# A one-core graph network: how the sort stage numbers the edges of a cell

## The edit

Inside a cell the edges are numbered by lane first, then by tile within the lane. A matmul with a triangular matrix over lanes now gives one offset per lane and source block for all twenty tiles; sixteen such matrices start the order at sixteen different lanes, one for each block in turn. VectorE adds the two halves of the one-hot ahead of these matmuls (ten in place of thirty wide ones), multiplies one-hot and offset for all tiles in one operation, folds the product, and adds the number of earlier tiles of the same lane with an equal key. ScalarE spreads the offset from PSUM over the twenty tiles. VectorE makes the bin values that GpSimd made. One-hot, slots and values are laid out with the tile innermost. The edge table has sixteen spare rows per lane in place of one for edges without a slot. The loops of VectorE, TensorE and ScalarE are unrolled, TensorE's attribute products have two PSUM tiles.

```diff
+TURNS = 16
+SPARES = 2 * GROUP
-    k.attr_cells = nc.dram_tensor("attr_cells", [EDGE_ROWS + P, D], F32).ap()
+    k.attr_cells = nc.dram_tensor("attr_cells", [EDGE_ROWS + SPARES * P, D], F32).ap()
...
-        hot = [piece(SPAN * HOT).rearrange("p (t b) -> p t b", t=SPAN) for _ in range(QUAD)]
-        sums = [piece(SPAN * HOT).rearrange("p (t b) -> p t b", t=SPAN) for _ in range(2)]
...
-        slot = [piece(SPAN * CELL).rearrange("p (t c) -> p t c", t=SPAN) for _ in range(2)]
-        value = [piece(2 * SPAN * CELL).rearrange("p (t f c) -> p t f c", t=SPAN, f=2) for _ in range(2)]
+        hot = [piece(SPAN * HOT).rearrange("p (b t) -> p b t", t=SPAN) for _ in range(QUAD)]
+        offset = [piece(SPAN * HOT).rearrange("p (b t) -> p b t", t=SPAN) for _ in range(2)]
+        slot = [piece(SPAN * CELL).rearrange("p (c t) -> p c t", t=SPAN) for _ in range(2)]
+        value = [piece(2 * SPAN * CELL).rearrange("p (f c t) -> p f c t", t=SPAN, f=2) for _ in range(2)]
...
-            def running(i, u):
...
-                    last = pool.tensor_tensor(target, sums[b][:, t, :], hot[u][:, t, :], ALU.add)
...
-            def values(i, u):
...
-                pool.tensor_tensor(
...
+            for turn in range(TURNS):
+                by = float(turn * (P // TURNS))
+                dve.tensor_scalar(wrap, ext, by, float(P), ALU.is_lt, ALU.mult).then_inc(order_step, 1)
+                dve.wait_ge(order_step, 3 * turn + 2)
+                dve.scalar_tensor_tensor(turned_to, ext, -by, wrap, ALU.add, ALU.add).then_inc(order_step, 1)
+                dve.wait_ge(order_step, 3 * turn + 3)
+                dve.tensor_scalar(orders[:, turn, :], turned_to[:, 0:P], turned_to[:, P:P + 1], None, ALU.is_gt
+                                  ).then_inc(order_step, 1)
+            dve.tensor_copy(lanes, k.iota1[:, 0:HOT].unsqueeze(2).to_broadcast([P, HOT, SPAN]))
+            dve.tensor_copy(slots, k.iota[:, 0:CELL].unsqueeze(2).to_broadcast([P, CELL, SPAN]))
+            dve.tensor_tensor(prior, k.iota[:, 0:SPAN].unsqueeze(1).to_broadcast([P, SPAN, SPAN]),
+                              k.iota[:, 0:SPAN].unsqueeze(2).to_broadcast([P, SPAN, SPAN]), ALU.is_lt)
...
+            def onehot(s):
+                u, at = s % QUAD, 5 * s
+                dve.tensor_scalar(keyed[u], span[u][:, 0, :], float(-P * s), None, ALU.add).then_inc(mask_step, 1)
+                dve.wait_ge(mask_step, at + 1)
+                dve.tensor_scalar(above, keyed[u], 0.5, None, ALU.is_ge).then_inc(mask_step, 1)
                 after(dve, binned, s - (QUAD - 1))
...
+                dve.tensor_tensor(hot[u], keyed[u].unsqueeze(1).to_broadcast([P, HOT, SPAN]), lanes,
+                                  ALU.is_equal).then_inc(hot_ready, 1)
+                dve.tensor_tensor(same, keyed[u].unsqueeze(1).to_broadcast([P, SPAN, SPAN]),
+                                  keyed[u].unsqueeze(2).to_broadcast([P, SPAN, SPAN]), ALU.is_equal
                                   ).then_inc(mask_step, 1)
...
-                    last = dve.scalar_tensor_tensor(junk[:, t_, :], hot[u][:, t_, :], 1.0,
-                                                    rank_bank(j)[:, at_:at_ + HOT], ALU.mult, ALU.mult,
-                                                    accum_out=rank[b][:, t_:t_ + 1])
...
+                dve.wait_ge(hot_ready, s + 1)
+                dve.tensor_tensor(fold[s % 2], hot[u][:, :, 0:SPAN // 2], hot[u][:, :, SPAN // 2:SPAN], ALU.add
+                                  ).then_inc(folded, 1)
+                dve.wait_ge(mask_step, at + 3)
+                dve.scalar_tensor_tensor(member[u], keyed[u], HOT + 0.5, above, ALU.is_le, ALU.mult
+                                         ).then_inc(mask_step, 1)
+                dve.tensor_tensor(same, same, prior, ALU.mult).then_inc(mask_step, 1)
+                dve.wait_ge(mask_step, at + 5)
+            def counted(s):
+                with nc.allow_low_precision(reason="counts up to 19"):
+                    dve.tensor_reduce(prod[:, HOT, :], same, AX.X, ALU.add).then_inc(rank_step, 1)
+            def ranks(s):
+                u, b, at = s % QUAD, s % 2, 7 * s
+                dve.wait_ge(spread, s + 1)
+                dve.tensor_copy(low16, span[u][:, 1:3, :]).then_inc(value_step, 1)
+                dve.tensor_tensor(prod[:, 0:HOT, :], hot[u], offset[b], ALU.mult).then_inc(used, 1)
+                dve.wait_ge(used, s + 1)
+                dve.tensor_tensor(prod[:, half:HOT, :], prod[:, half:HOT, :], prod[:, 0:half, :], ALU.add
+                                  ).then_inc(rank_step, 1)
+                dve.wait_ge(rank_step, at + 2)
+                for n, (lo, rows) in enumerate(((half, 26), (half + 26, 13))):
+                    dve.tensor_tensor(prod[:, lo + rows:lo + 2 * rows, :], prod[:, lo + rows:lo + 2 * rows, :],
+                                      prod[:, lo:lo + rows, :], ALU.add).then_inc(rank_step, 1)
+                    dve.wait_ge(rank_step, at + 3 + n)
+                dve.tensor_reduce(rank, prod[:, HOT - 12:HOT + 1, :].rearrange("p b t -> p t b"), AX.X, ALU.add
+                                  ).then_inc(rank_step, 1)
+                dve.wait_ge(rank_step, at + 5)
+                dve.tensor_tensor(rank, rank, span[u][:, 3, :], ALU.mult).then_inc(rank_step, 1)
+                dve.wait_ge(rank_step, at + 6)
+                dve.tensor_tensor(place[b], rank, span[u][:, 4, :], ALU.add).then_inc(rank_step, 1)
+                dve.wait_ge(rank_step, at + 7)
                 after(dve, value_done, s - 1)
...
+                dve.tensor_tensor(slot[b], place[b].unsqueeze(1).to_broadcast([P, CELL, SPAN]), slots,
                                   ALU.is_equal).then_inc(slot_ready, 1)
                 dve.scalar_tensor_tensor(at_value, place[b], float(EDGE_QUADS), span[u][:, 6, :], ALU.mult, ALU.add
                                          ).then_inc(at_step, 1)
                 dve.scalar_tensor_tensor(inside, place[b], CELL - 0.5, member[u], ALU.is_le, ALU.mult
                                          ).then_inc(at_step, 1)
...
+                dve.scalar_tensor_tensor(spilled[:, s * SPAN:(s + 1) * SPAN], place[b], CELL - 0.5,
+                                         span[u][:, 5, :], ALU.is_ge, ALU.mult)
+                first = dve.value_load(starts[0:1, s:s + 1], min_val=0, max_val=TILES - SPAN)
+                dve.wait_ge(slot_ready, s + 1)
+                dve.wait_ge(value_step, s + 1)
+                after(dve, binned, s - 1)
+                dve.tensor_tensor(value[b], slot[b].unsqueeze(1).to_broadcast([P, 2, CELL, SPAN]),
+                                  low16.unsqueeze(2).to_broadcast([P, 2, CELL, SPAN]), ALU.mult).then_inc(value_done, 1)
                 dve.wait_ge(at_step, s * 3 + 2)
...
                 dve.tensor_tensor(at_value, at_value, inside, ALU.mult).then_inc(at_step, 1)
                 dve.wait_ge(at_step, s * 3 + 3)
                 dve.wait_ge(at_added, s + 1)
...
                 window = k.edge_at[:, bass.ds(first, SPAN)]
                 dve.tensor_tensor(window, window, at_value, ALU.add).then_inc(at_added, 1)
...
+            for s in range(BLOCKS + 1):
+                if s > 0:
+                    counted(s - 1)
+                if s < BLOCKS:
+                    onehot(s)
+                if s > 0:
+                    ranks(s - 1)
+            dve.wait_ge(at_added, BLOCKS + 1)
...
-            link(dve.tensor_scalar(lost, k.edge_at[:, :], 0.0, trash, ALU.is_equal, ALU.mult))
+            spares = k.small[0][:, 32:32 + SPARES]
+            dve.scalar_tensor_tensor(spares, k.iota[:, 0:SPARES], float(P), trash.to_broadcast([P, SPARES]),
+                                     ALU.mult, ALU.add)
+            link(dve.tensor_scalar(lost, k.edge_at[:, :], 0.0, None, ALU.is_equal))
+            lost3 = lost.rearrange("p (g t) -> p g t", t=SPARES)
+            link(dve.tensor_tensor(lost3, lost3, spares.unsqueeze(1).to_broadcast([P, TILES // SPARES, SPARES]),
+                                   ALU.mult))
...
+            def totals(s):
+                pe.wait_ge(folded, s + 1)
+                after(pe, spread, s - 1)
+                for t in range(SPAN // 2):
+                    mm = pe.matmul(ps_offset[s % 2][:, 0:HOT], orders[:, s % TURNS, :], fold[s % 2][:, :, t],
+                                   start=t == 0, stop=t == SPAN // 2 - 1)
+                mm.then_inc(totalled, 1)
+            def bin_products(s):
                 pe.wait_ge(value_done, s + 1)
                 after(pe, cells_ready, s)
                 for t in range(SPAN):
...
+                    mm = pe.matmul(ps_cells[0:HOT, 0:2 * CELL].rearrange("p (f c) -> p f c", f=2),
+                                   hot[s % QUAD][:, :, t], value[s % 2][:, :, :, t], start=t == 0, stop=t == SPAN - 1)
                 mm.then_inc(binned, 1)
...
+            def attr_products(g):
+                pe.wait_ge(attr_in[g % 4], g // 4 * 16 + 16)
+                after(pe, attr_copied, g - 1)
```

(180 more changed lines are left out.)

55 lines of the change are left out of this document (13 added, 42 removed).

## The computation

```python
def layer(h, src, dst):                       # layers 1, 2 and 4
    agg = segment_sum(h[src], dst)            # mean over the degree
    return norm(relu(concat([h, agg]) @ W + b))
def edge_layer(h, e, src, dst):               # layer 3
    hidden = relu(concat([h[src], e]) @ W1 + b1)
    agg = segment_sum(hidden @ W2 + b2, dst)
    return relu(concat([h, agg]) @ W3 + b3)
```

## Baseline

| | us |
|---|---|
| median of 3 runs | 6664.48 |
| lowest, highest | 6658.02, 6675.36 |
| profiled execution, own time | 6657.93 |
| its span | 6656.3 |
| PE (TensorE) busy | 4891.2 (73%) |
| DVE (VectorE) busy | 4299.4 (65%) |
| ACT (ScalarE) busy | 2885.8 (43%) |
| POOL (GpSimd) busy | 3784.9 (57%) |

### Its profile

The page is one execution under the profiler, slowest core; times in us unless marked ns, Lnnn a source line. Parts: engine busy times, 40 slices in busy tenths (PEclk is TensorE's granted clock), DMA queues, the critical chain, the costliest instruction groups (busy, mean ns, idle before and its releaser), DMA issues. The chain is left out here.

```text
span 6656.3 us, 231972 instructions
## 1 busy us (share of the span) xinstructions
PE 4891.2 (73%) x94208; PEld 3770.7 (57%) x94208; DVE 4299.4 (65%) x9968; ACT 2885.8 (43%) x4324; POOL 3784.9 (57%) x4508
## 2 busy tenths in 40 slices
PE   1666666647777754888868888687777779988888
PEld 0444444335555543666656666566666657766776
DVE  4888888874545456554455455477778766656665
ACT  0111111125544534666655555322222268876676
POOL 1777777767877766877787787455555510000000
PEclk9666666668888876998979998788888889999999
DMA  4444444433333323444467777566666633433333
GB/s 98 150 154 154 157 154 154 154 100 130 123 130 130 128 89 97 167 151 156 145 202 249 236 246 240 195 249 254 245 246 248 226 122 142 146 126 125 120 126 102
DMA packets 493713, 1092.84 MB, mean 164 GB/s; under 512 B 256833, under 2 KB 260097, under 8 KB 492822
## 3 DMA queue, kind: packets, MB, share of 16 engines
q1 hardware_dynamic: 336100, 955.95, 41.7%
q10 hardware_dynamic: 102994, 68.66, 3.2%
q0 software_dynamic: 53728, 55.00, 2.6%
HBM read 772.53 MB, written 299.69 MB: 161 GB/s over the span
## 5 line engine op out<-in xcount | busy, mean ns | idle before, releaser
L1646 ACT CAST room<-c_ps_rows 128x768 bf16<-128x768 f32 (+1 forms) x3080 | 2333.3, 803 | 1380.3 <-PE c_ps_rows L1674 1324.9
L1525 POOL DMA_INDIRECT attr_cells<-bench,edge_at x1661 | 2047.5, 1233 | 524.9 <-issue 524.9
L1674 PE MATMUL c_ps_rows<-yw_nm,room 128*32 128x192 bf16 (+1 forms) x49000 | 1520.3, 261 | 822.1 <-DVE room L1548 718.3
L1674 PEld LDWEIGHTS c_ps_rows<-yw_nm,room 128*32 128x32 bf16 x49000 | 1014.0, 100 | 1166.9 <-DVE room L1548 545.2
L1696 PE MATMUL c_ps_sum<-room 128*128 128x192 bf16 (+1 forms) x12250 | 1535.3, 266 | 18.0 <-issue 7.2
L1696 PEld LDWEIGHTS c_ps_sum<-room 128*128 128x128 bf16 x12250 | 1186.0, 148 | 276.2 <-issue 265.6
L1553 DVE TENSOR_TENSOR room<-bench 128x3584 bf16<-128x3584 bf16 x490 | 989.1, 2018 | 86.0 <-DMA cell_picks<-room 74.4
L1548 DVE TENSOR_SCALAR room<-room,lane 128x3200 bf16<-128x3200 bf16 x490 | 528.5, 1079 | 421.7 <-DMA room<-cell_src_rows 326.8
L518 POOL TENSOR_TENSOR yw_nm<-yw_nm 128x102 bf16<-128x102 bf16 x1900 | 703.7, 409 | 0.0
L1585 DVE TENSOR_REDUCE bench<-c_ps_sum 128x64 f32<-128x192 f32 x490 | 173.3, 354 | 754.4 <-PE c_ps_sum L1696 754.3
L1926 PE MATMUL e_ps_rows<-h_nm,room 128*32 128x64 f32 x19600 | 424.2, 239 | 142.6 <-issue 117.0
(11 more groups left out here) (350 smaller groups left out, 6498.8 us busy)
## 6 DMA issues: line engine op xcount, KB each, us to landing
room<-cell_src_rows SPq DMA_DIRECT2D x490, 800.0 KB, 6.4
cell_picks<-room SPq DMA_DIRECT2D x98, 896.0 KB
yw_nm<-cell_picks SPq DMA_DIRECT2D x98, 896.0 KB, 7.5
attr_cells<-h_nm SPq DMA_DIRECT2D x98, 832.0 KB, 4.7
yw_nm<-attr_cells SPq DMA_DIRECT2D x98, 832.0 KB, 4.6
room<-cell_dst_rows SPq DMA_DIRECT2D x98, 800.0 KB, 4.2
h_nm<-in_attr SPq DMA_DIRECT2D x208, 256.0 KB, 2.8
attr_edges<-h_nm ACTq DMA_DIRECT2D x208, 256.0 KB, 2.6
```

The source lines that it names most:

```text
L1525: pool.indirect_dma_start(k.attr_cells[:, :], bass.IndirectOffsetOnAxis(ap=k.edge_at[:, at_tile:at_tile + 1].bitcast(I32), axis=0), attr[n ...
L1646: act.copy(got[m % 4][:, 0:BATCH * wide].rearrange("p (a c) -> p a c", a=2), ps_rows[m % 2][:, :].rearrange("p (a c) -> p a c", a=2)[:, :, ...
L1674: mm = pe.matmul(ps_rows[m % 2][c * CELL:(c + 1) * CELL, at:at + wide], hot[d % 2][:, cell * CELL:(cell + 1) * CELL], k.parts3[:, cell, 0: ...
```

## Forecast, written ahead of the run

VectorE was taken to bound the sort loop at 13.0 us a block; its new work summed to 9.7 us, saving 3.3 us over 100 blocks, 330 us off 6,656. Forecast 6,335 us, range 6,190 to 6,500.

## Measured

The edit saved 4.6% of the run time.

The changed kernel takes 6353.95 us (median of 4 runs, 6344.58 to 6365.4) against 6661.25 us before (median of 4, 6657.31 to 6675.36). The ratio is 0.9536, with a 95% interval of 0.9514 to 0.9557: 307 us less.

The account below looks back on a forecast made before the run.

Parts of the forecast that it names:

- The stage and its limit: Sort stage before the change: 100 blocks at 13.0 us, VectorE setting the pace, about 1,300 of 6,656 us.
- The forecast pace: Sort loop after the change: 9.7 us a block on VectorE, saving 3.3 us over 100 blocks, 330 us.
- The removed term: VectorE, sort stage: twenty rank products with accumulator reads, 5.3 us a block, and the mixed-type one-hot, 2,790 ns, go.
- The added term: VectorE's new sort block: 5.4 us bf16 work, 1.0 reductions, 2.1 small operations, 1.2 waits; 9.7 us.
- The ten larger bf16 operations: VectorE, sort stage: one-hot, product, bin values, folds, slots and equal-key matrices, 9,620 elements at 0.56 ns, 5.4 us a block.
- The two reductions and eleven small ones: VectorE, sort stage: 1.0 us for two reductions and 2.1 us for eleven 20-wide operations in each block.
- TensorE fits in 9.7 us: Sort stage: TensorE, busy 8.3 us a block before, loses most wide rank products, so its ten totals fit.
- strongest way to the other side: Sort stage: stride-20 reads triple bin products to 13.7 us, TensorE's pace near 17, time about 7,060; chance of slower 0.07.
- Later stages: Edge-row scatters after the sort: new slot numbers change addresses only; counted as nothing, range widened by some tens of us.

## Review

### Why the prediction held, and where its steps did not

The time, 6,354 us, lies in the range of 6,190 to 6,500 us, and the gain is 307 us where 330 were forecast. The number came out, but its main cause was another than the one that the prediction gave: most of the gain is VectorE no longer held up by GpSimd, 2.62 of 3.06 us a block when GpSimd is silenced in the kernel before.

- *The stage and its limit.* The prediction had VectorE set the pace of the sort loop before, at 13.0 us a block. That VectorE was the limit was right, and the pace was 12.81 us over the whole loop. The whole gain arose there: 99 steps at 3.06 us less are 303 us. The 0.19 us between 13.0 and 12.81 are most of what the gain fell short of 330.
- *The main cause was not named.* The prediction put the gain down to less work on VectorE. With GpSimd's part of the old loop nearly taken away and VectorE's instructions left as they were, the pace fell from 12.81 to 10.19 us, and VectorE's busy time from 11.40 to 8.26 us a block. In the changed kernel it is 8.83, so the new instructions are by themselves no less work, with the bin values (0.83 us) taken over from GpSimd. The opposite run agrees: nineteen additions a block put beside the changed kernel, read by nobody, cost 111 us, or 1.08 us a block; taking eighteen of the nineteen from the kernel before had taken off 1.15. GpSimd's bin-value product, 1.47 us in the kernel before, was not put back. The sign was in the trace of before: a mask product of 20 elements took 1,365 ns on average there, and 240 with GpSimd silent. The Trainium skill, "GPSIMD Engine Reference", section "1. Specifications", says GpSimd shares its SBUF interfaces with VectorE and contends with its instructions that have two SBUF inputs or run in a 2-port mode. The traces agree: a two-input operation of 20 elements takes 332 ns beside GpSimd's additions and 172 without, while the rank product with one operand in PSUM takes 254 and 255 ns. Not every two-input operation is longer in a given run: a product of 2,040 elements stayed at 1,208 ns beside the additions, while GpSimd's own additions stretched from 352 to as much as 1,427 ns.
- *Why the number came out all the same.* The forecast pace was built up afresh from durations that have no hold-up in them, and the pace that it was taken from was a measured one with the hold-up in it. So the difference caught a gain whose cause the prediction did not see.
- *The removed term was too large.* The rank products and accumulator reads were priced at 5.3 us a block by their summed busy times. These overlap: in the timeline of before the twenty products start 0.18 us apart, 3.6 us in all. The term does not enter the sum, so this error cost the forecast nothing.
- *The added term was near, by errors that cancel in part.* VectorE's new block was put at 9.7 us; with TensorE relieved it was 9.30. The ten larger bf16 operations take 6.77 us (1,214 + 1,215 + 825 + 691 + 683 + 569 + 492 + 430 + 359 + 295 ns) where 5.4 was said. The two reductions and eleven small ones came near their estimates (1.2 and 1.9 us for 1.0 and 2.1). But neighbouring instructions overlap by about 1.0 us a block, which the sum lacks, and VectorE is idle for 0.46 us and not 1.2.
- *"TensorE fits in 9.7 us" failed.* It sets the pace. It was busy for all 300 us of the middle stretch; taking 29.6 us of VectorE's work out of that stretch left the time at 6,353.5 us, and letting the bin products read packed operands brought it to 6,305.6 us. The reason is the one that the prediction named as its strongest way to the other side: one-hot and values are read with a stride of 20 elements (40 bytes). Twenty bin products take 3.90 us so and 1.94 us packed. The factor was two and not three, and the rival had multiplied a mean of 229 ns by twenty where twenty pipelined products take 1.94 us, so the pace came to 9.75 us and not to 17. TensorE carried a second burden that no run took away: its matmuls kept to their slower durations throughout, so that the sixteen attribute matmuls, done twice a block, took 1.97 us each time, where the kernel before did part of them in 1.11. The Trainium skill, "SBUF — State Buffer", section "Door 1: The DMA port swizzle", says that consecutive accesses to one line of 16 bytes run at full bandwidth and that each access that crosses to a new line pays a penalty; at 40 bytes every access crosses, and the doubling agrees.
- *Luck.* The forecast's 9.7 us a block lies by the measured 9.75 because VectorE was put 0.4 us too long and TensorE's limit, 0.45 us above VectorE's own pace, was left out.
- *Later stages.* That they count for nothing was right: 5,168 us from the first scatter to the end before, 5,173 after. But turning the order of the lanes was taken for a matter of addresses only. With one fixed order (and one spare row) the kernel took 53,856 us, as the fast cell passes were no longer chosen.

In sum a block went 12.81 → 10.19 us by GpSimd's silence, → 9.30 by the new VectorE block, → 9.75 by TensorE's strided reads. The step to 9.30 came from less idle time and not from less work: VectorE idles 1.94 us a block in the kernel before with GpSimd nearly silent, mostly between small dependent operations, and 0.46 in the changed kernel with packed reads. Whether the new order of its instructions or the unrolled loops did that was not run. The first two steps were run on two different kernels, so the split between them is exact only as far as their other differences don't matter; in the nearly silent kernel VectorE waited 0.5 us a block for TensorE (15.3 us in the middle stretch), which would move a part of the 0.89 us to the first step.

### What to carry to other kernels

Before pricing a VectorE stage by its instructions, compare the mean of one small two-input operation with its shortest duration: if it is several times as long while GpSimd is at work, the engine beside it is the cost. Even moving GpSimd's work onto VectorE can then win: the bin values take VectorE 0.83 us a block, and making them on GpSimd had cost the loop 1.47. A layout that suits VectorE has to be priced at its other reader too, and a pipelined group by its elapsed time, never by count times duration. A change in the order of data may serve a capacity condition somewhere else; find out whether one exists before calling the order neutral.

### What the runs showed of the hardware

- One small VectorE operation can be held for nearly the length of a GpSimd instruction: 1,847 ns beside GpSimd's product of 1,280 elements (2,365 ns), 206 ns without it. In the kernel before the mask product of 20 elements takes 240 ns in some blocks and about 2,400 in others (2,417 at the longest); its mean of 1,365 ns in the middle stretch mixes the two.
- The granted clock of TensorE could not be taken at its word here. In the changed kernel the records give 1.00 for the sort stage (100 to 1,100 us), in the middle of which TensorE is busy without a break, yet sixteen attribute matmuls take 1.97 us, and none of the 3,328 is shorter than 417 ns. In the kernel before the same sixteen take 1.97 us where the clock reads 0.50 and 1.11 us where it reads 1.00 (single ones 271 ns at the shortest). The durations are those of the lower level of 1.2 GHz. Packing the bin products didn't change it (417 ns). The Trainium skill, "TensorE: Matmul & The Clock Gate", Part 1, warns that recorded clock events on trn2 have been seen to be unreliable. Which it was here, a missing record or another cause of the slow products, stays open. By an estimate from these rows, two groups of attribute matmuls at 1.11 us in place of 1.97 would take 1.7 us off TensorE's 9.75 us a block, and it would not set the pace even with the strided reads; no run shows it.
- VectorE's bin-value product shows 0.5 us of idle time a block put down to "issue" in the changed kernel (39.5 us over 82 blocks), and 1.3 us over 86 blocks with the bin products packed. It went with TensorE's backlog, and the code has this product wait for the bin products of the block two before it, though no row names the wait.
